# Latent attention on one core: 36-row score operands, 9-column values, spread preparations, two load queues

### What does this kernel compute?

```python
c_q, c_kv = x @ W_DQ, x @ W_DKV              # x: layernorm of 2048 x 128; latents of 32
Qr = rope(c_q @ W_QR)                        # 16 heads x 4
Kr = rope(x @ W_KR)                          # 4, the same for all heads
Q = concat(c_q @ W_UQ, Qr)                   # 16 heads x 12
K = concat(c_kv @ W_UK, Kr)
V = c_kv @ W_UV                              # 16 heads x 8
x = x + softmax(causal(Q K^T / sqrt(12))) V @ W_O
```

### What does the change do?

The three parts stand in rows 0, 12 and 24, and the score step reads only these 36 rows; the zeroing of the stack is dropped. A value tile holds 9 columns a head (8 values and a one) instead of 32, the zeroing of its padding is dropped, and the value matmul writes 9 rows. A preparation handles one half of the heads it used to handle, with both sides (queries and keys) in one PSUM pair: one slot and two matmuls instead of two and four. Of the direct ones two stand ahead of unit 0 and the others up to unit 14; the compact ones stand at units 17 to 24 and 42 to 48, and the rope steps, before at unit 0, at units 27 to 33. Two of the four value projections come behind the first preparations. The weights are loaded from ScalarE's queue, cos and sin from SyncE's with a semaphore of their own. ScalarE's first exponential is a dummy at the start. Two of GpSimd's preparations for the next stage move to later units.

```diff
-ROWS = [0, 12, 32]
+ROWS = [0, 12, 24]
+ROWN = 36
...
-        vpad = arena.take(T, NH, 32)
+        vpad = arena.take(T, NH, DH + 1)
+        cosT, sinT = arena.take(S), arena.take(S)
+        arena.at = T * NH * 32
         stack = [[rounded.take(2, S) for _ in range(2)] for _ in range(2)]
         parts = rounded.take(2, 2, 2, NB)
-        cosT, sinT = arena.take(S), arena.take(S)
-        arena.at -= 2 * S
         pring = arena.take(6, 2, NB)
...
-        AHEAD = {0: [("direct", 0)] + [("rope", b) for b in range(G)], 1: [("direct", 1)], 6: [("direct", 2)],
-                 13: [("direct", 3)], 9: [("compact", 0)], 11: [("compact", 1)], 16: [("compact", 2)], 18: [("compact", 3)]}
+        AHEAD = {0: [("direct", 0, 0), ("direct", 1, 0)], 1: [("direct", 0, 1)], 2: [("direct", 1, 1)],
+                 6: [("direct", 0, 2)], 8: [("direct", 1, 2)], 10: [("direct", 0, 3)], 14: [("direct", 1, 3)],
+                 17: [("compact", 0, 0)], 19: [("compact", 0, 1)], 21: [("compact", 0, 2)], 24: [("compact", 0, 3)],
+                 27: [("rope", 0, 0)], 29: [("rope", 0, 1)], 31: [("rope", 0, 2)], 33: [("rope", 0, 3)],
+                 42: [("compact", 1, 0)], 44: [("compact", 1, 1)], 46: [("compact", 1, 2)], 48: [("compact", 1, 3)]}
         RING, place = [], {}
         for n in range(len(UNITS)):
-            for kind, b in AHEAD.get(n, []):
-                for side in range(1 if kind == "rope" else 2):
-                    place[(kind, side, b)] = len(RING)
-                    RING.append((kind, side, b))
+            for item in AHEAD.get(n, []):
+                place[item] = len(RING)
+                RING.append(item)
             for h in range(2):
                 place[("scores", n, h)] = len(RING)
                 RING.append(("scores", n, h))
+        home = [pair[(m + 1) % 3] for m in range(len(RING))]
...
+        def mla_weights(act):
+            act.dma_start(m_dqT[0:DL, :], I["WDQT"]).then_inc(a_w, 16)
...
+            act.dma_start(m_w[96:P, :], I["WUKc"]).then_inc(a_w2, 16)
...
             sp.wait_ge(m_zeroed, 2)
             for rows in (slice(0, 32), slice(64, 96)):
-                sp.dma_start(cosT[rows, :], I["cosT"][rows, :]).then_inc(a_w2, 16)
-                sp.dma_start(sinT[rows, :], I["sinT"][rows, :]).then_inc(a_w2, 16)
+                sp.dma_start(cosT[rows, :], I["cosT"][rows, :]).then_inc(a_cos, 16)
+                sp.dma_start(sinT[rows, :], I["sinT"][rows, :]).then_inc(a_cos, 16)
             sp.dma_start(m_wo, I["WO"]).then_inc(a_wo2, 16)
...
-            for c in range(len(compacts)):
+            for c in range(G):
                 out(c)
             back(1)
+            for c in range(G, 2 * G):
+                out(c)
             ffn_load(sp)
             back(2)
             back(3)
...
-            for b in range(G):
-                pool.wait_ge(a_clip, place[("rope", 0, b)] + 1)
-                rope_add(pool, 1, b)
-            pool.memset(stack[1][0].bitcast(F32), 0.0)
-            pool.memset(stack[1][1].bitcast(F32), 0.0).then_inc(a_zero, 1)
-            for n, (g, qb, kt) in enumerate(UNITS):
-                if masked[n]:
+            for m, (kind, n, h) in enumerate(RING):
+                if kind == "rope":
+                    pool.wait_ge(a_clip, m + 1)
+                    rope_add(pool, 1, h)
+                elif kind == "scores":
+                    _, qb, kt = UNITS[n]
                     c = first_col(qb, kt)
-                    for h in range(2):
-                        r = (2 * n + h) % 6
-                        pool.wait_ge(a_clip, place[("scores", n, h)] + 1)
+                    r = (2 * n + h) % 6
+                    if masked[n]:
+                        pool.wait_ge(a_clip, m + 1)
 
                         pool.affine_select(out=pring[:, r, :, c:c + P], in_=pring[:, r, :, c:c + P],
                                            compare_op=ALU.is_ge, fill=0.0, base=0,
                                            pattern=[[0, 2], [1, P]], channel_multiplier=-1).then_inc(a_mask, 1)
-                loop_hook(n)
+                    if h == 1:
+                        loop_hook(n)
...
+            value_copy(0)
+            value_copy(1)
             for m, (kind, n, h) in enumerate(RING):
                 if kind == "rope":
                     continue
+                if m == 2:
+                    value_copy(2)
+                    value_copy(3)
...
-                    elif r == 0:
-                        act.wait_ge(a_clip, place[("rope", 0, G - 1)] + 1)
-                    act.activation(pring[:, r % 6, :, c:NB], pair[m % 3][:, :, c:NB], ACT.Exp,
+                    act.activation(pring[:, r % 6, :, c:NB], home[m][:, :, c:NB], ACT.Exp,
                                    scale=float(1.0 / np.sqrt(np.float32(DQK)))).then_inc(a_exp, 1)
                 elif kind == "direct":
-                    act.activation(stack[0][n][:, :, NB * h:NB * (h + 1)], pair[m % 3][:, :, :], ACT.Identity,
-                                   scale=m_sel[:, 2 * n:2 * n + 1]).then_inc(a_exp, 1)
+                    for side in range(2):
+                        ins = act.activation(stack[0][side][:, n, NB * h:NB * (h + 1)], home[m][:, side, :],
+                                             ACT.Identity, scale=m_sel[:, 1 - side:2 - side])
+                    ins.then_inc(a_exp, 1)
...
                 if kind == "direct":
-                    to = stack[0][n][:, :, NB * h:NB * (h + 1)]
-                    dve.scalar_tensor_tensor(to, pair[m % 3][:, :, :], m_sel[:, 2 * n + 1:2 * n + 2], to.bitcast(F32),
-                                             ALU.mult, ALU.add).then_inc(a_clip, 1)
+                    for side in range(2):
+                        to = stack[0][side][:, n, NB * h:NB * (h + 1)]
+                        ins = dve.scalar_tensor_tensor(to, home[m][:, side, :], m_sel[:, 3 - side:4 - side],
+                                                       to.bitcast(F32), ALU.mult, ALU.add)
+                    ins.then_inc(a_clip, 1)
...
-                    pe.wait_ge(a_w2, 240)
+                    pe.wait_ge(a_w2, 176)
...
             value(0)
+            project(3)
             value(1)
-            project(3)
-            value(2)
-            value(3)
...
             def prepare(m):
 
-                kind, _, b = RING[m]
+                kind, a, b = RING[m]
                 free(m)
-                free(m + 1)
                 if m == 0:
                     pe.wait_ge(m_zeroed, 8)
-                pe.wait_ge(a_z, b + 1 if kind == "direct" else G + b + 1)
-                for a in range(2):
-                    for side in range(2):
-                        rows = slice(64 * side, 64 * side + 64)
-                        half, n = (0, P) if kind == "direct" else (a, CP)
-                        w = m_wd if kind == "direct" else m_w
-                        ins = pe.matmul(pair[(m + side) % 3][0:n, a, :], w[rows, n * a:n * (a + 1)],
-                                        z[rows, half, NB * b:NB * (b + 1)], tile_position=(64 * side, 0))
-                        if a == 1:
-                            ins.then_inc(a_scores, 1)
+                half, n, w = (0, P, m_wd) if kind == "direct" else (a, CP, m_w)
+                pe.wait_ge(a_z, G * half + b + 1)
+                for side in range(2):
+                    rows = slice(64 * side, 64 * side + 64)
+                    ins = pe.matmul(home[m][0:n, side, :], w[rows, n * a:n * (a + 1)],
+                                    z[rows, half, NB * b:NB * (b + 1)], tile_position=(64 * side, 0))
+                ins.then_inc(a_scores, 1)
...
-                        rows = slice(64 * i, 64 * (i + 1))
-                        ins = pe.matmul(pair[m % 3][:, i, c:NB], stack[g % 2][1][rows, h, P * kt:P * (kt + 1)],
+                        rows = slice(64 * i, 64 * i + ROWN)
+                        ins = pe.matmul(home[m][:, i, c:NB], stack[g % 2][1][rows, h, P * kt:P * (kt + 1)],
                                         stack[g % 2][0][rows, h, NB * qb + c:NB * (qb + 1)], tile_position=(64 * i, 0))
...
-                    ins = pe.matmul(bank[6 + j % 2][32 * head:32 * head + 32, c:NB], vpad[:, kt, 4 * g + head, :],
+                    ins = pe.matmul(bank[6 + j % 2][32 * head:32 * head + DH + 1, c:NB], vpad[:, kt, 4 * g + head, :],
...
                 if n == 0:
+                    value(2)
+                    value(3)
                     pe.wait_ge(a_vcopied, G)
+                    pe.wait_ge(a_vzero, 1)
                 scores(n)
...
-            pool.memset(vpad[:, 4:10], 0.0).then_inc(a_vzero, 1)
-            pool.wait_ge(a_vzero, 3)
-            pool.memset(vpad[:, :, :, DH:DH + 1], 1.0).then_inc(a_vzero, 1)
...
-                if (g, qb, kt) == (1, 1, 7):
+                if (g, qb, kt) == (1, 2, 11):
                     ffn_rows_gpsimd(pool)
-                if (g, qb, kt) == (1, 2, 11):
+                if (g, qb, kt) == (1, 3, 15):
                     ffn_tokens_gpsimd(pool)
...
```

(128 more changed lines are left out.)

### What does the profiler show before the change?

The page is one execution under the profiler, slowest core; times in us unless marked ns, Lnnn a source line. Parts: engine busy times, 40 slices in busy tenths (PEclk is TensorE's granted clock), DMA queues, the critical chain, the costliest instruction groups (busy, mean ns, idle before and its releaser), DMA issues.

```text
span 1382.2 us, 22391 instructions
## 1 busy us (share of the span) xinstructions
PE 1238.9 (90%) x8474; PEld 890.8 (64%) x8474; DVE 927.3 (67%) x2150; ACT 720.5 (52%) x1078; POOL 520.0 (38%) x532
## 2 busy tenths in 40 slices
PE   6688999998885857989999999989997899999998
PEld 3222333332364746878888888868775799987886
DVE  4766787776777776865566657576665466667665
ACT  3468898988722233823333333355554444465554
POOL 5411262248443435322333333155555000045554
PEclk9889999999977978979999999999998899999999
DMA  3036723200010003000000000111100000103200
GB/s 74 1 92 139 118 27 41 30 1 1 1 39 1 1 1 131 35 1 2 1 1 2 1 2 2 62 63 62 62 1 0 1 1 1 62 1 124 69 8 16
DMA packets 19755, 44.16 MB, mean 32 GB/s; under 512 B 4736, under 2 KB 10080, under 8 KB 18016
## 3 DMA queue, kind: packets, MB, share of 16 engines
q1 hardware_dynamic: 19648, 42.73, 12.3%
HBM read 35.25 MB, written 7.47 MB: 31 GB/s over the span
## 4 chain that ended last, share of the span: by engine, by line
PE 68%; DVE 15%; ACT 7%; POOL 4%; issue 4%; SPq 1%; DMA 0%; POOLq 0%; ACTq 0%; DVEq 0%
PE pair L1800 11%; PE pair L631 6%; PE pair L1961 6%; ACT arena L437 5%; PE pair L1600 4%; PE pair L2167 4%; PE pair L616 4%; PE pair L1632 3%; PE pair L2140 3%; DVE arena L513 2%; PE pair L1674 2%; PE pair L1622 2%; PE pair L1657 2%; PE pair L1662 2%; PE pair L1638 2%
## 5 line engine op out<-in xcount | busy, mean ns | idle before, releaser
L437 ACT ACTIVATE arena<-pair 128x1024 f32<-128x1024 f32 (+3 forms) x320 | 258.1, 956 | 50.0 <-PE pair L616 42.7
L513 DVE TENSOR_SCALAR arena<-arena 128x1024 f32<-128x1024 f32 (+3 forms) x320 | 209.9, 678 | 70.1 <-ACT arena L437 67.9
L1800 PE MATMUL pair<-rounded 128*128 128x512 f32 x864 | 222.5, 394 | 0.0
L1871 POOL TENSOR_TENSOR arena<-arena 128x512 f32<-128x512 f32 x128 | 165.4, 1293 | 129.8 <-ACT arena L1810 128.9
L1800 PEld LDWEIGHTS pair<-rounded 128*128 128x128 f32 x864 | 161.8, 189 | 34.1 <-ACT arena L1810 0.2
L631 PE MATMUL pair<-arena 128*32 128x512 f32 (+3 forms) x1280 | 156.1, 561 | 11.4 <-POOL arena L374 10.2
L1827 DVE TENSOR_TENSOR pair<-pair,arena 128x512 f32<-128x512 f32 x144 | 100.4, 698 | 95.1 <-POOL arena L1871 91.0
L616 PE MATMUL pair<-rounded 64*128 64x512 f32 (+1 forms) x640 | 133.2, 473 | 26.8 <-DVE rounded L503 12.3
L616 PEld LDWEIGHTS pair<-rounded 64*128 64x128 f32 x640 | 56.3, 190 | 154.1 <-ACT arena L437 108.3
L1398 POOL TENSOR_TENSOR arena<-arena 128x512 f32<-128x512 f32 x64 | 80.3, 1286 | 157.4 <-ACT rounded L1431 157.4
L374 POOL TENSOR_SCALAR_AFFINE_SELECT arena<-arena 128x256 f32<-128x256 f32 x128 | 63.5, 523 | 200.0 <-DVE arena L513 200.0
(11 more groups left out here) (338 smaller groups left out, 2250.7 us busy)
## 6 DMA issues: line engine op xcount, KB each, us to landing
arena<-combine SPq DMA_DIRECT2D x32, 512.0 KB, 5.8
rounded<-split_parts SPq DMA_DIRECT2D x36, 192.0 KB
split_parts<-rounded SPq DMA_DIRECT2D x16, 384.0 KB, 4.6
arena<-in_G_w SPq DMA_DIRECT2D x3, 1152.0 KB, 10.2
x<-in_x SPq DMA_DIRECT2D x4, 256.0 KB, 3.5
arena<-in_C_wqkT SPq DMA_DIRECT2D x1, 1024.0 KB, 4.9
arena<-in_C_wnat SPq DMA_DIRECT2D x1, 1024.0 KB, 4.8
out<-x SPq DMA_DIRECT2D x4, 256.0 KB, 2.3
```

The source lines that it names most:

```text
L437: act.activation(pring[:, r % 6, :, c:NB], pair[m % 3][:, :, c:NB], ACT.Exp, scale=float(1.0 / np.sqrt(np.float32(DQK)))).then_inc(a_exp, 1)
L513: dve.tensor_scalar(pring[:, r, :, c:NB], pring[:, r, :, c:NB], 1.0 / top, top, ALU.max, ALU.min).then_inc(a_clip, 1)
L1800: ins = pe.matmul(bank[mm % 2] if a == 0 else bank[2 + mm % 4], source[:, GI * e + P * i:GI * e + P * (i + 1)], xr[:, v, NB * b:NB * (b + ...
L1871: pool.tensor_tensor(g_s[:, mm % 3, :], g_s[:, mm % 3, :], weights_of(rep, b)[:, e - 1, :], ALU.mult).then_inc(g_sw, 1)
```

### What were the times without the change?

| what | value |
|---|---|
| median of 3 runs (lowest to highest) | 1384.83 us (1382.88 to 1385.12) |
| the profiled execution: its own time, its span | 1383.9 us, 1382.2 us |
| busy: TensorE, VectorE, ScalarE, GpSimd | 1238.9, 927.3, 720.5, 520.0 us |
| the attention's exponentials (L437): 320, busy | 258.1 us |
| the clips (L513): 320, busy | 209.9 us |
| score matmuls (L616), value matmuls (L631): busy | 133.2 us, 156.1 us |

### What was predicted before the run?

The prediction took the attention's first 120 us as bound by chains, then ScalarE and TensorE as nearly full to 370 us. Terms 5 + 3 + 7 + 2 + 5 = 22 us gave 1363 us, between 1350 and 1375 us.

### Did it help?

New time over old: 0.9958, so close to no change.

The changed kernel takes 1377.47 us, the median of 20 runs (1370.09 to 1385.29); the kernel before took 1383.06 us in 20 runs beside it (1382.11 to 1385.12). The ratio is 0.9958, with a 95% interval of 0.994 to 0.9975: 5.6 us faster, where 22 us were forecast, and outside the stated range. The runs of the changed kernel spread over 15 us, those of the kernel before over 3 us; the mean granted clock of a run was 0.947 in the fastest and 0.933 in the slowest. The profiled execution has a span of 1377.2 us at a mean clock of 0.937, near the median.

A forecast was written before the change was run, and what follows sets the result against it.

The forecast's parts named there:

- The steady loop should keep its pace: Loop from 120 to 370 us, ScalarE and TensorE both nearly full: no change in pace, the gain must come from the start.
- the rival: TensorE in the loop: narrower matmuls let the clock fall to 1.2 GHz, costing 30 us, about 1393 us; slower: 0.09.
- The zeroing that stalled the clips: Start of attention: without GpSimd's zeroing of the stack, 7 us of stall go, and about 2 us of low clock behind it.
- Two load queues: First projection, waiting for the sine table behind all weights: with two queues the weights land about 5 us sooner.
- Rope steps and preparations: Rope steps postponed from before the first exponential to units 27 to 33: 3 us; preparations of one slot, spread: 5 us.

### Why was the prediction wrong?

**The main cause.** The changed kernel won time at its start, a lead of 15.5 us at the 55th of the 160 units of work, and lost 11.3 us of it in the steady loop behind that. The score matmuls, narrowed from 64 to 36 rows, lost TensorE's full clock (2.4 GHz) more easily and stayed longer at the lower level (1.2 GHz). Kernels that differ in the rows read by the score matmuls alone took 1367.95 us with 64 rows and 1380.09 us with 36, at mean granted clocks of 0.951 to 0.957 and of 0.933 to 0.947. In three pairs of kernels the 36 rows cost 9 to 12 us (12.1 us here; 8.8 us with a preparation of GpSimd moved, and 10.1 us, 1367.22 against 1357.10 us, with the load queues and the rest of GpSimd's work rearranged as well; in these two the kernel with 64 rows also zeroes the rows it adds). The forecast gain was 22 us, the measured one 5.6 us: the rows are most of the 16 us that are missing.

**"The steady loop should keep its pace, as the matmuls' count and column lengths stay."** This is the step that failed. Count and lengths did stay, and at full clock the matmuls took what they took before: 0.73 us for a pair of score steps of full width, with 36 rows and with 64. But the changed kernel ran stretches of the loop at a granted clock near 0.5 while TensorE was busy for 10.00 us of 10, as between 220 and 230 us; there the same pair took 1.22 us. From the 55th unit to the last it spent 34.1 us at the lower level, the kernel before 3.4 us, and its lead fell from 15.5 to 4.2 us. With 64 rows it was 10.2 us, and the lead fell from 19.3 to 16.4 us only.

**The rival that came true.** The prediction named a fall of the clock through fewer rows and columns as the strongest way to the other side and put a time of 1393 us to it, with a chance of 0.09 for a slower kernel. The mechanism was right for the rows and wrong for the columns: giving the value matmuls their 32 columns back brought 1383.48 us, no gain, and 32 columns beside 64 rows gave 1368.89 against 1367.95 us. It took 9 to 12 us where the rival priced 30, so it ate most of the gain without turning it. It should have stood in the sum and the range, not beside them: no row of the profile before showed matmuls of this width, so "keeps its pace" was an assumption.

**Why a busy engine stayed at the low level.** The Trainium skill, TensorE: Matmul & The Clock Gate, Part 1, says that the clock follows how busy TensorE has recently been, and that idling throttles it. The traces agree that the dips shown here come at waits (1.77 us before the dip at 216 us, 2.90 us before the one at 308 us, but only 0.26 and 0.51 us around the one at 281 us in the rearranged kernel with 36 rows). They do not agree that being busy, as the profile counts it, is enough: at 36 rows the low stretch went on under a full engine, and at 64 rows the same place was back at clock 1.00 after 220 us. What in the narrower matmul counts is not shown; only that 36 rows lose it, and that 44 rows came to 1366.04 us.

**The zeroing that stalled the clips: 7 us and 2 us of low clock, forecast 9.** Moved away alone in the kernel before, it gave 6.0 us (1377.81 against 1383.78 us). The two clips fell from 8.23 us to 1.61 us together, as forecast. In the profiled execution, the slowest of the five, part of the lead (5.9 us at unit 5, 3.1 us at unit 20) was lost again among the preparations that stand there.

**Two load queues: forecast 5 us.** The prediction took it that the weights land about 5 us sooner when they have a queue of their own. In the changed kernel the first projection came 2.07 us earlier, at 15.06 us. That came from no longer waiting for the sine table, not from the second queue: with all loads on one queue again, cos and sin behind the weights but on a semaphore of their own, the first projection started at 11.30 instead of 15.55 us, and the time fell from 1365.03 to 1361.56 us. With cos and sin under way beside the weights, the last weight needed 7.1 us to land instead of 1.7 us. This agrees with the Trainium skill, DMA: Bandwidth & Descriptors, "Issuing engines are not separate DMA queues": transfers of all engines run on the same 16 DMA engines and interleave.

**Rope steps and preparations: 3 and 5 us.** These were not measured one by one. With 64 rows and GpSimd's preparation moved, the kernel took 1365.03 us, 18.8 us less than the kernel before, where the sum was 22 us; the lead was 21.6 us at unit 55 in the fastest of its runs. So the start was sized about right in all. The terms for the queues and the zeroing were too large (2 and 6 us measured of 5 and 9), so the other steps of the start gave more than their 8 us; that they made up for it was luck, and which of them did is not shown.

**A term that was missing.** The change lets GpSimd make a table for the next stage just where the masks of two short blocks follow. TensorE waited 1.77 us there. Moving that work twelve units earlier gained 2.9 us at 64 rows and 3.6 us at 36 rows.

What stays open: why 32 columns at 36 rows came out at 1383.48 us, above the changed kernel's 1377.47 us (the runs overlap, the intervals of the two ratios, 0.9976 to 1.0013 and 0.994 to 0.9975, do not); whether the rows of the keys or those of the queries matter, as all versions shorten both; and how the time depends on the rows between 36 and 44.

### What carries over to other kernels?

In this kernel a matmul that reads fewer rows takes the same time at the same clock (0.73 us for four, with 36 rows or 64), but does not hold the clock as well: after narrowing one, look at the granted clock in windows of the loop where TensorE is full, and time a version that reads zero rows as filler. Removing a zeroing from the path of other engines paid 6.0 of the 9 us that the rows of the trace promised. A second issuing queue did not make the weights land sooner here (7.1 against 1.7 us); put what is waited for first, and give what is needed later a semaphore of its own.

### What did the runs show of the hardware that was not expected?

- Score matmuls over 36 rows instead of 64, otherwise the same program: 1380.09 against 1367.95 us, with runs spread over 13 us instead of 4 us, and, in the changed kernel with its 36 rows, a granted clock near 0.5 in stretches where TensorE is busy without a break (10.00 us of 10 from 220 to 230 us).
- The columns written by the value matmuls, 9 or 32, made no gain at either width of the rows (with 32 instead of 9: 1368.89 against 1367.95 us at 64 rows, 1383.48 against 1377.47 us at 36).
- A 24 KB transfer landed in 1.7 us on the queue of the large ones, ahead of them, and in 7.1 us on another queue beside them.
